# Zero columns of the scan's decay tiles cleared by VectorE behind the next state's scan, all embeddings in the prologue, and a new step order in both state-space phases

## The chip, the cores and the metric

The kernel runs on one core of one Trainium2 chip. The metric is the device time of one execution in microseconds. Five engines work side by side and meet only at semaphores: TensorE (PE, with its weight loads as PEld), VectorE (DVE), ScalarE (ACT), GpSimd (POOL), and SyncE (SP), which issues the DMAs.

## The reference

A batch of 64 images of 96x96x3 goes through a patch embedding and two residual layers. Cut to what the change touches:

```python
h = concat([class_embed, patches @ W.T + b]) + position_embed      # (64, 37, 192)
# layer 0, mixer, on layernorm(h); 384 channels, 16 states
xi, res = split(x @ W_in);  xi = silu(conv4(xi) + conv_b)
delta, B, C = split(xi @ W_x);  delta = softplus(delta @ W_dt + b_dt)
dA = delta * A;  dB_u = delta * xi * B
S = exp(suffix_sum(dA shifted by one))
y = sum_n( cumsum(dB_u * S) / (S + 1e-12) * C ) + xi * Dp
h = h + (y * silu(res)) @ W_out
# layer 0, expert part: 8 experts, the best 2 of each token
# layer 1, mixer: a forward and a backward mamba on layernorm(h), true recurrences
#   s = exp(dt * A) * s + dt * xc * B;  y = sum_n s * C
# layer 1, tree part: 21 nodes, 10 steps down per token
```

## The kernel before

The phases run one after another: `ratio_phase` (embedding and the first mixer, tiles named `a_...`), `expert_phase` (`b_`, `s_`, `e_`, `g_`), `mix_phase` (the two directions of the second mixer, tiles `c_...`), `tree_phase` (`d_`). The order of the work on every engine is written out by hand, engine by engine, with semaphores between them.

The 64 images are cut into 8 chunks of 8 images, 296 tokens each. In `ratio_phase` a unit is one chunk (8 units). In `mix_phase` a unit is one chunk in one direction (16 units, two to a chunk, called even and odd here). The 384 channels lie as three blocks of 128 partitions side by side, so a state's tile is 128x888.

A unit is a loop over 16 states, and every engine has its own loop `for s in range(STATES)`, into which the steps of the neighbouring units are hung: those of `front` (the next unit: projection `f_xi`, `f_gate`, convolution `f_conv`, `f_silu`, `f_dbl`, `f_dt`, softplus in `f_abs`, `logs`, `f_soft`, then `f_dx`, `f_suffix`), and those of `tail` (the last unit: `t_y`, `t_out`, `t_h`, `t_cent`, `t_mean`, `t_var`). The number at which a step stands, as in `if s == 11`, says before which state's work its engine does it. I call the work of state n on VectorE slot n.

For one state n of `ratio_phase`: ScalarE writes the decay tile `dec[n % 2]` in PSUM: one copy of a zero column (line 1383, so that the scan restarts at each image) and three exponentials (line 1386); then it writes `ratio[n % 4]` with three tanh (line 1398). GpSimd multiplies `dx` by a row of B (`b_product`, line 1054), `B_AHEAD` states ahead. VectorE scans (line 1535), multiplies by ratio plus one (line 1542), and for the 6 states outside `R_POOLED` also by the row of C (line 1547). For the 10 states in `R_POOLED` GpSimd does that (line 1059). TensorE adds the products up in `ps_y` (line 1117). There are two decay tiles, so `decay(x, n)` waits for the last VectorE product that read state n-2:

```python
if p in R_POOLED:
    act.wait_ge(s_rh, back * STATES + p + 1)
else:
    act.wait_ge(s_cdir, back * HD + R_DIRECT.index(p) + 1)
```

The embedding of chunk x+4 (`f_tok`, 12 matmuls of 96x288 a chunk, line 1132) stands at s == 14 of unit x on TensorE, and VectorE adds the position rows to it (`tokens`, lines 1485 and 1488) at s == 0 of the next unit. Four chunks are embedded ahead of the loop.

`mix_phase` is built alike, without ratio and suffix. Its decay tiles of states 6, 7, 10 and 11 (`SIDE_DECAY`) lie in SBUF (`side`), and their scans go from SBUF to SBUF; the others lie in PSUM. `DECAY_ORDER` is the order in which ScalarE makes them, with `f_xpad`, `f_graw`, `f_silu`, `f_soft` in between.

## Time and profile before

| | us |
|---|---|
| median of 3 timed runs (2445.9 to 2455.64) | 2447.6 |
| the profiled execution | 2430.31 |
| its span, first to last instruction | 2427.7 |
| granted TensorE clock, mean, as a share of full speed | 0.853 |
| prologue, up to the first scan of `ratio_phase` | 110.67 |
| the 8 units of `ratio_phase` | 638.33 |
| end of that phase, expert phase, start of `mix_phase` | 691.00 |
| the 16 units of `mix_phase`, nearly | 930.00 |
| rest | 57.70 |

The last five lines cut the span into stretches; busy times of each engine in them are in the section of rows. An engine's busy share in a stretch says how near it is to being the limit; the waits say which semaphore it stood at, and which engine gave it.

### The profile page before, as it was taken

The numbers are of one execution on the slowest core, as the hardware profiler recorded it, in microseconds if no ns is written. First come the engines' busy times: TensorE is split into PE (matmuls) and PEld (weight loads), VectorE is DVE, ScalarE is ACT, GpSimd is POOL, SyncE is SP. The second block draws the span as 40 slices with busy tenths as digits, with TensorE's granted clock in tenths as the row PEclk, the third lists the DMA queues.
The fourth block names the chain that finished last, engine by engine and source line by source line (L and its number), as shares of the span: only waits on it lengthen the run. The fifth ranks groups of instructions, "written<-read, shape, count | busy, mean of one in ns | idle before, by whom it ended". The sixth has DMA issues, their size and how long they took to land. (4 is left out here: it accounts for less than half of the span.)

```text
span 2427.7 us, 22610 instructions
## 1 busy us (share of the span) xinstructions
PE 1759.1 (72%) x6372; PEld 1101.1 (45%) x6373; DVE 1504.4 (62%) x1349; ACT 1181.2 (49%) x2618; POOL 1484.9 (61%) x784
## 2 busy tenths in 40 slices
PE   5577767866765009999980048888888888889876
PEld 3344434533433006777760034555555555555533
DVE  1278768777885002322322217998888888888894
ACT  0489669678972001111110026666666565656640
POOL 0477767777791760000007609999888888989890
PEclk9788989978886559999995567999999999989986
DMA  2322112121113810000001122222222222222211
GB/s 88 132 96 86 45 66 85 37 82 67 69 34 95 212 34 23 23 26 26 23 21 32 31 73 94 105 87 81 81 81 81 81 81 81 86 84 102 85 47 30
DMA packets 74580, 169.33 MB, mean 70 GB/s; under 512 B 21627, under 2 KB 43260, under 8 KB 74524
## 3 DMA queue, kind: packets, MB, share of 16 engines
q1 hardware_dynamic: 58140, 161.12, 20.2%
q0 software_dynamic: 16384, 7.55, 1.5%
q8 instruction: 25, 0.41, 0.1%
q14 instruction: 31, 0.25, 0.0%
HBM read 151.53 MB, written 16.83 MB: 69 GB/s over the span
## 5 line engine op out<-in xcount | busy, mean ns | idle before, releaser
L379 POOL TENSOR_TENSOR c_val<-c_dx,c_rows 128x888 f32<-128x888 f32 x256 | 552.5, 2186 | 15.9 <-PE c_ps_y L451 14.0
L451 PE MATMUL c_ps_y<-c_val,ident 128*128 128x444 f32 x1024 | 442.1, 579 | 78.6 <-DVE c_val L761 75.9
L756 DVE TENSOR_TENSOR_SCAN c_dec<-c_dec,c_val 128x888 f32<-128x888 f32 x192 | 384.7, 2004 | 54.0 <-ACT c_dec L678 47.5
L451 PEld LDWEIGHTS c_ps_y<-c_val,ident 128*128 128x128 f32 x1024 | 203.3, 203 | 275.8 <-issue 160.7
L1054 POOL TENSOR_TENSOR a_val<-a_dx,a_rows 128x888 f32<-128x888 f32 x128 | 263.3, 2069 | 22.5 <-PE a_ps_y L1117 21.8
L1117 PE MATMUL a_ps_y<-a_val,a_half_id 128*128 128x444 f32 x512 | 236.3, 609 | 52.8 <-DVE a_val L1547 36.8
L1535 DVE TENSOR_TENSOR_SCAN a_dec<-a_dec,a_val 128x888 f32<-128x888 f32 x128 | 256.7, 2006 | 27.2 <-ACT a_dec L1386 26.0
L2027 DVE TENSOR_TENSOR e_hid<-e_act_g,e_ps_gu 128x384 f32<-128x384 f32 x88 | 48.8, 554 | 332.3 <-ACT e_act_g L2009 329.8
L1059 POOL TENSOR_TENSOR a_val<-a_val,a_rows 128x888 f32<-128x888 f32 x80 | 165.0, 2062 | 142.0 <-DVE a_val L1542 141.6
L2103 POOL COPY g_idx<-b_slots 74x8 uint32 (+1 forms) x8 | 1.6, 201 | 366.4 <-ACTq L2077 366.3
L384 POOL TENSOR_TENSOR c_val<-c_val,c_rows 128x888 f32<-128x888 f32 x64 | 161.0, 2516 | 87.8 <-DVE c_val L756 87.8
L1398 ACT ACTIVATE a_ratio<-a_suffix,a_shift,a_half_a 128x296 f32<-128x296 f32 x384 | 213.5, 619 | 0.0
L761 DVE TENSOR_TENSOR c_val<-c_dec,c_rows 128x888 f32<-128x888 f32 x192 | 207.9, 1083 | 6.6
L2009 ACT ACTIVATE e_act_g<-e_ps_gu 128x384 f32<-128x384 f32 x88 | 43.2, 491 | 294.5 <-PE e_ps_gu L1956 294.5
L1117 PEld LDWEIGHTS a_ps_y<-a_val,a_half_id 128*128 128x128 f32 x512 | 107.7, 215 | 161.9 <-issue 89.2
L1386 ACT ACTIVATE a_dec<-a_delta,a_m_a 128x288 f32<-128x288 f32 x384 | 171.1, 486 | 0.0
L756 DVE TENSOR_TENSOR_SCAN c_val<-c_side,c_val 128x888 f32<-128x888 f32 x64 | 163.8, 2582 | 0.0
L675 ACT ACTIVATE c_dec<-c_zeros 128x24 f32<-128x24 f32 x192 | 35.9, 187 | 217.8 <-DVE c_val L761 212.9
L1956 PE MATMUL e_ps_gu<-b_w_gate,e_zxt 96*128 x352 | 129.7, 491 | 0.6 <-ACT e_zxt L2004 0.6
L1956 PE MATMUL e_ps_gu<-b_w_up,e_zxt 96*128 x352 | 129.2, 490 | 0.0
L678 ACT ACTIVATE c_dec<-c_delta,c_mf_a 128x288 f32<-128x288 f32 x288 | 128.3, 487 | 0.0
L678 ACT ACTIVATE c_dec<-c_delta,c_mb_a 128x288 f32<-128x288 f32 x288 | 128.3, 487 | 0.0
(260 smaller groups left out, 3094.6 us busy)
## 6 DMA issues: line engine op xcount, KB each, us to landing
c_rows<-rows SPq DMA_DIRECT2D x128, 592.0 KB, 5.0
a_rows<-rows SPq DMA_DIRECT2D x64, 592.0 KB, 4.5
a_xin<-in_x SPq DMA_DIRECT2D x8, 864.0 KB, 4.6
b_w_gate<-in_w_gate SPq DMA_DIRECT2D x8, 576.0 KB, 10.7
b_w_up<-in_w_up SPq DMA_DIRECT2D x8, 576.0 KB, 12.3
b_w_down<-in_w_down SPq DMA_DIRECT2D x8, 576.0 KB, 13.4
z_slots<-a_zero_row SPq DMA_DIRECT2D x1, 4224.0 KB, 18.7
e_zx<-z_slots SPq DMA_DIRECT2D x44, 96.0 KB, 1.9
```

The lines of the kernel that those rows point to most:

```text
L379: g.tensor_tensor(val[n % VALS][:, :, :], dx[x.buf][:, :, :], row(n, 0), ALU.mult).then_inc(s_val, 1)
L451: m = mm(ps_y[:, h, 0:YB], ident[:, :], v[:, h * YB:(h + 1) * YB], start=lead, stop=last)
L678: m = a(d[:, j * CI:(j + 1) * CI, rest], imgs(delta[x.buf][:, j, :])[:, :, rest], ACT.Exp, scale=x.b.a[:, at:at + 1])
L756: v_.tensor_tensor_scan(out, d, v, 0.0, ALU.mult, ALU.add).then_inc(s_scan, 1)
L761: v_.tensor_tensor(val[n % VALS][:, :, :], h, row(n, 1), ALU.mult).then_inc(s_cdir, 1)
L1054: g.tensor_tensor(val[n % VALS][:, :, :], dx[:, :, :], row(n, 0), ALU.mult).then_inc(s_val, 1)
L1059: g.tensor_tensor(v, v, row(n, 1), ALU.mult).then_inc(s_cpool, 1)
L1117: m = mm(ps_y[:, h, 0:YB], half_id[:, :], v[:, h * YB:(h + 1) * YB], start=lead, stop=last)
L1386: m = a(d[:, j * CI:(j + 1) * CI, 1:SEQ], delta[x % 2][:, j, :, 1:SEQ], ACT.Exp, scale=b.a[:, at:at + 1])
L1398: m = a(imgs(r[:, j * CT:(j + 1) * CT]), suffix[x % 2][:, j, :, 1:SEQ1], ACT.Tanh, scale=half_a[:, at:at + 1], bias=shift[:, :])
L1535: v_.tensor_tensor_scan(d, d, flat(val[n % VALS][:, :, :]), 0.0, ALU.mult, ALU.add).then_inc(s_scan, 1)
L1956: m = mm(ps_gu[h][:, g_, 0:HH], zxt[i][:, kk, :], w[:, bass.ds(e, 1), kk, h * HH:(h + 1) * HH].rearrange("p a n -> p (a n)"), start=(kk == ...
```

## The change

Parts, in `ratio_phase` where nothing else is said:

1. The zero column is no longer written by ScalarE. VectorE writes it with a memset (128x24 elements, line 1454 of the new kernel), and ScalarE's `decay(x, n)` waits for that memset alone (`s_free`). The memset for the tile that state s-1 leaves stands behind the scan of state s. Two memsets ahead of the loop clear both tiles for the first use.
2. All 8 chunks are embedded ahead of the loop. The input tiles `xin` (now two) share the storage of `ratio`; chunk 1 is loaded between the first weights, and chunks 2 to 7 as TensorE finishes with each tile. `f_tok` and `tokens` leave the loop.
3. The gate's projection comes after the convolution (it was ahead of it), and its silu reads PSUM; the raw copy `f_graw` goes. `f_silu` now also makes the ratios of states 6 and 7, between the silu of `xc` and that of the gate. `xc` has two buffers.
4. Steps move: on ScalarE `f_silu` from s == 5 to 4, `f_xdbl` 7 to 6, `f_abs` 9 to 8, `logs` 10 to 9, the square of `before` 8 to 10, that of `behind` 13 to 15; on VectorE `f_soft` 11 to 12, `f_suffix` and `t_h` 13 to 14, `t_cent`, `keep_var` and `t_store` 14 to 15; on GpSimd `f_dx` 12 to 13, the `norm_z` 13 to 11 and 12; on TensorE `f_conv` 3 to 1, `f_gate` 2 to 4, `f_dt` 8 to 7, `t_var` 14 to 15.
5. `R_AHEAD` goes from 3 to 2, and `B_AHEAD`, which both phases use, from 4 to 3.
6. In `mix_phase`: `DECAY_ORDER` makes the SBUF decays 6 and 7 one place earlier; `f_graw` stands behind the decay of state 4 instead of ahead of it; the square of `before` moves from state 9 to 13; on VectorE `cent` from 8 to 9, `f_soft` 11 to 12, `t_h` 13 to 14; on GpSimd `f_dx` 12 to 13.
7. The preset waits for one semaphore in place of two.

```diff
-DECAY_ORDER = (0, 1, 2, 3, 6, 4, 7, 5, 8, 9, 10, 11, 12, 13, 14, 15)
+DECAY_ORDER = (0, 1, 2, 6, 3, 7, 4, 5, 8, 9, 10, 11, 12, 13, 14, 15)
-B_AHEAD = 4
+B_AHEAD = 3
-R_AHEAD = 3
+R_AHEAD = 2
...
-                        if n == 4 and front is not None:
+                        if n == 5 and front is not None:
                             f_graw(front)
-                        if n == 9 and norm is not None:
+                        if n == 13 and norm is not None:
                             norm_sq(before, norm)
...
-            sp.dma_start(xin[:, :, :], t["x"][0]).then_inc(s_x, 16)
+            sp.dma_start(xin[0], t["x"][0]).then_inc(s_x[0], 16)
             sp.dma_start(w_tok[:, :, :], t["w_tok"]).then_inc(s_load, 16)
+            sp.dma_start(xin[1], t["x"][1]).then_inc(s_x[1], 16)
...
             def f_gate(f):
+                pe.wait_ge(s_xc, f * J + J)
+                project_in(f, 1, s_gp)
+
+            def f_conv(f):
                 pe.wait_ge(s_xpad, f + 1)
-                project_in(f, 1, s_gp)
-
-            def f_conv(f):
-                pe.wait_ge(s_graw, f + 1)
...
                 def front(self, f):
                     f_tok(0)
+                    f_tok(1)
                     f_mean(0)
-                    f_tok(1)
+                    f_tok(2)
                     pe.wait_ge(before.s_cent, 1)
                     f_var(0)
-                    f_tok(2)
+                    f_tok(3)
                     pe.wait_ge(before.s_kept, 1)
                     f_mean(1)
+                    f_tok(4)
                     pe.wait_ge(before.s_cent, 2)
                     f_var(1)
                     pe.wait_ge(before.s_kept, 2)
                     f_xi(f)
+                    f_tok(5)
+                    f_conv(f)
+                    f_tok(6)
                     f_gate(f)
-                    f_conv(f)
+                    f_tok(7)
                     f_dbl(f)
...
-            def f_silu(f):
+            def f_silu(f, between):
                 use_set("silu_and_others")
                 act.wait_ge(s_conv, f + 1)
                 for j in range(J):
-                    a(xc[:, j, :], ps_j(j), ACT.Silu, bias=b.col(V_CONVB, j)).then_inc(s_xc, 1)
-                act.wait_ge(s_graw, f + 1)
-                a(gate[f % 2][:, :, :], gate[f % 2][:, :, :], ACT.Silu).then_inc(s_gate, 1)
+                    a(xc[f % 2][:, j, :], ps_j(j), ACT.Silu, bias=b.col(V_CONVB, j)).then_inc(s_xc, 1)
+                between()
+                act.wait_ge(s_gp, f + 1)
+                a(flat(gate[f % 2][:, :, :]), ps_3, ACT.Silu).then_inc(s_gate, 1)
                 use_set("exp_and_others")
...
-                back, p = (x, n - 2) if n >= 2 else (x - 1, n + STATES - 2)
-                if back >= 0:
-                    if p in R_POOLED:
-                        act.wait_ge(s_rh, back * STATES + p + 1)
-                    else:
-                        act.wait_ge(s_cdir, back * HD + R_DIRECT.index(p) + 1)
+                act.wait_ge(s_free, x * STATES + n + 1)
                 d = seqs(dec[n % 2][:, 0:FLAT])
-                a(d[:, :, 0:1], zeros[:, :].unsqueeze(2), ACT.Copy)
...
+            def clear(n):
+                v_.memset(seqs(dec[n % 2][:, 0:FLAT])[:, :, 0:1], 0.0).then_inc(s_free, 1)
+
+            def clear_after(x, n):
+                if x + 1 == UNITS and n + 2 >= STATES:
+                    return
+                if n in R_POOLED:
+                    dve.wait_ge(s_rh, x * STATES + n + 1)
+                else:
+                    dve.wait_ge(s_cdir, x * HD + R_DIRECT.index(n) + 1)
+                clear(n)
...
                         scan(x, s)
+                        if s > 0:
+                            clear_after(x, s - 1)
+                        elif x > 0:
+                            clear_after(x - 1, STATES - 1)
                         times_ratio(x, s)
```

Order on VectorE in `ratio_phase`, states 2 and 3 of unit 0, before (a scan is printed as SCALAR_TENSOR_TENSOR; `a_dec0` and `a_dec1` are the two decay tiles; `a_s_dec` counts ScalarE's decays):

```order
L1535 SCALAR_TENSOR_TENSOR a_dec0<-a_dec0,a_val2 128x888 [waits a_s_dec,a_s_val]
L1542 SCALAR_TENSOR_TENSOR a_val2<-a_ratio2,a_dec0 128x888 [waits a_s_ratio,a_s_scan]
L1535 SCALAR_TENSOR_TENSOR a_dec1<-a_dec1,a_val3 128x888 [waits a_s_dec,a_s_val]
L1542 SCALAR_TENSOR_TENSOR a_dec1<-a_ratio3,a_dec1 128x888 [waits a_s_ratio,a_s_scan]
L1547 TENSOR_TENSOR a_val3<-a_dec1,a_rows1 128x888 [waits a_s_rh]
```

The same place now:

```order
L1539 SCALAR_TENSOR_TENSOR a_dec0<-a_dec0,a_val2 128x888 [waits a_s_dec,a_s_val]
L1454 MEMSET a_dec1 128x24 [waits a_s_rh]
L1546 SCALAR_TENSOR_TENSOR a_val2<-a_ratio,a_dec0 128x888 [waits a_s_ratio,a_s_scan]
L1539 SCALAR_TENSOR_TENSOR a_dec1<-a_dec1,a_val3 128x888 [waits a_s_dec,a_s_val]
L1454 MEMSET a_dec0 128x24 [waits a_s_rh]
L1546 SCALAR_TENSOR_TENSOR a_dec1<-a_ratio,a_dec1 128x888 [waits a_s_ratio,a_s_scan]
L1551 TENSOR_TENSOR a_val3<-a_dec1,a_rows1 128x888 [waits a_s_rh]
```

Before, the tile that a product had just left was ScalarE's at once; now it is handed over by a memset that stands one scan later.

Order on ScalarE around the silu of the next unit, unit 0, before (`a_s_rh` counts the products of line 1542, `a_s_graw` the raw copies of the gate):

```order
L1383 ACTIVATE a_dec0<-a_zeros 128x24 [waits a_s_rh]
L1386 ACTIVATE a_dec0<-a_delta0,a_m0_a 128x8x36 x3
L1398 ACTIVATE a_ratio3<-a_suffix0,a_shift,a_half_a 128x296 [waits a_s_rh]
L1398 ACTIVATE a_ratio3<-a_suffix0,a_shift,a_half_a 128x296 x2
L1326 ACT_TABLE_LOAD
L1329 ACTIVATE a_xc<-a_ps,a_m0_vec 128x296 [waits a_s_conv]
L1329 ACTIVATE a_xc<-a_ps,a_m0_vec 128x296 x2
L1331 ACTIVATE a_gate1<-a_gate1 128x888 [waits a_s_graw]
L1332 ACT_TABLE_LOAD
```

And now (`a_s_free` counts the memsets, `a_s_gp` the gate's projections on TensorE):

```order
L1375 ACTIVATE a_dec1<-a_delta0,a_m0_a 128x8x36 [waits a_s_free]
L1375 ACTIVATE a_dec1<-a_delta0,a_m0_a 128x8x36 x2
L1387 ACTIVATE a_ratio<-a_suffix0,a_shift,a_half_a 128x296 [waits a_s_rh]
L1387 ACTIVATE a_ratio<-a_suffix0,a_shift,a_half_a 128x296 x2
L1320 ACT_TABLE_LOAD
L1323 ACTIVATE a_xc1<-a_ps,a_m0_vec 128x296 [waits a_s_conv]
L1323 ACTIVATE a_xc1<-a_ps,a_m0_vec 128x296 x2
L1387 ACTIVATE a_ratio<-a_suffix0,a_shift,a_half_a 128x296 [waits a_s_rh]
L1387 ACTIVATE a_ratio<-a_suffix0,a_shift,a_half_a 128x296 x2
L1387 ACTIVATE a_ratio<-a_suffix0,a_shift,a_half_a 128x296 [waits a_s_rh]
L1387 ACTIVATE a_ratio<-a_suffix0,a_shift,a_half_a 128x296 x2
L1326 ACTIVATE a_gate1<-a_ps 128x888 [waits a_s_gp]
```

The two sets of tanh that belong to states 6 and 7 now stand between the silu of `xc` and the gate's, ahead of the decay of state 6.

## Rows read from the trace of the kernel before

**Rows 1.** Stretches: start:end, length, busy of PE PEld DVE ACT POOL, clock, DMA.

```profile
110.67:749.00 638.33, 463.98 (x1488) 273.85 (x1489) 496.75 (x383) 502.02 (x1058) 469.71 (x229) 0.85 0.20 69
...
1440.00:2370.00 930.00, 790.12 (x2738) 476.77 (x2737) 807.88 (x529) 575.36 (x1351) 806.98 (x373) 0.94 0.24 84
```

**Rows 2.** VectorE's waits, 110.67 to 749 us: total, times, longest.

```profile
DVE a_ps L1517 <- ACT a_lnx L1364: 47.4, 7, 6.8
DVE a_dec L1535 <- ACT a_dec L1386: 26.0, 10, 3.4
DVE h_all L1485 <- PE a_ps L1132: 25.5, 7, 5.6
DVE a_rstds L1513 <- PE a_ps L1104: 19.4, 4, 5.9
```

**Rows 3.** VectorE, timeline, unit 4: start, length, instruction.

```profile
457.93 2.01 DVE L1535 TENSOR_TENSOR_SCAN a_dec<-a_dec,a_val 128x888 f32<-128x888 f32 x1
460.96 2.01 DVE L1535 TENSOR_TENSOR_SCAN a_dec<-a_dec,a_val 128x888 f32<-128x888 f32 x1
...
465.13 2.00 DVE L1535 TENSOR_TENSOR_SCAN a_dec<-a_dec,a_val 128x888 f32<-128x888 f32 x1
```

**Rows 4.** ScalarE, timeline, unit 4.

```profile
465.37 1.33 ACT L1386 ACTIVATE a_dec<-a_delta,a_m_a 128x288 f32<-128x288 f32 x3
466.65 1.67 ACT L1398 ACTIVATE a_ratio<-a_suffix,a_shift,a_half_a 128x296 f32<-128x296 f32 x3
...
473.85 0.95 ACT L1331 ACTIVATE a_gate<-a_gate 128x888 f32<-128x888 f32 x1
...
488.87 1.28 ACT L1343 ACTIVATE a_ex<-a_ps,a_m_vec 128x296 f32<-128x296 f32 x3
...
493.20 0.17 ACT L1383 ACTIVATE a_dec<-a_zeros 128x24 f32<-128x24 f32 x1
...
496.27 1.28 ACT L1361 ACT_TABLE_LOAD   x1
...
501.32 0.19 ACT L1383 ACTIVATE a_dec<-a_zeros 128x24 f32<-128x24 f32 x1
```

**Rows 5.** TensorE, timeline, the gate's projection in unit 4.

```profile
457.95 3.33 PE L1148 MATMUL a_ps<-a_before_z,a_m_w_in 96*128 96x296 f32 x16 [1.02 <-ACT a_m_xpad L1319]
```

**Rows 6.** VectorE, timeline, slots 14 and 15 of unit 4; idle time ahead in brackets.

```profile
509.86 0.74 DVE L1557 TENSOR_TENSOR h_all<-h_all,a_ps 96x592 f32<-96x592 f32 x1
...
519.84 0.46 DVE L1513 COPY a_rstds<-a_ps 96x296 f32<-96x296 f32 x1 [5.53 <-PE a_ps L1104]
```

**Rows 7.** TensorE, timeline, prologue.

```profile
17.78 7.87 PE L1132 MATMUL a_ps<-a_xin,a_w_tok 128*96 128x288 f32 x24 [17.78 <-DVE a_m_skip L1471]
...
74.61 1.97 PE L1178 MATMUL a_ps<-a_xdbl,a_m_w_dt 12*128 12x296 f32 x8 [0.96 <-DVE a_before_z L1493]
```

**Rows 8.** VectorE, timeline, end of the prologue.

```profile
101.00 0.46 DVE L1513 COPY a_rstds<-a_ps 96x296 f32<-96x296 f32 x1 [11.36 <-POOL a_before_z L1064]
...
110.67 2.00 DVE L1535 TENSOR_TENSOR_SCAN a_dec<-a_dec,a_val 128x888 f32<-128x888 f32 x1
```

**Rows 9.** VectorE's waits, 1440 to 2370 us.

```profile
DVE c_ps L745 <- ACT c_lnx L664: 69.6, 16, 39.5
DVE c_dec L756 <- ACT c_dec L678: 47.5, 29, 4.2
DVE c_before_cent L740 <- PE c_ps L438: 16.8, 7, 2.4
```

**Rows 10.** Costliest groups: busy, mean ns of one, idle ahead and its releaser.

```profile
L379 POOL TENSOR_TENSOR c_val<-c_dx,c_rows 128x888 f32<-128x888 f32 x256 | 552.5, 2186 | 15.9 <-PE c_ps_y L451 14.0
...
L1054 POOL TENSOR_TENSOR a_val<-a_dx,a_rows 128x888 f32<-128x888 f32 x128 | 263.3, 2069 | 22.5 <-PE a_ps_y L1117 21.8
...
L384 POOL TENSOR_TENSOR c_val<-c_val,c_rows 128x888 f32<-128x888 f32 x64 | 161.0, 2516 | 87.8 <-DVE c_val L756 87.8
...
L756 DVE TENSOR_TENSOR_SCAN c_val<-c_side,c_val 128x888 f32<-128x888 f32 x64 | 163.8, 2582 | 0.0
```

More of the change, by code:

```diff
@@ L412, in main @@
                                 c_product(x, n)
-                        if s == 12 and front is not None:
+                        if s == 13 and front is not None:
                             f_dx(front)
@@ L793, in main @@
                             t_y(tail)
-                        if s == 8 and norm is not None:
+                        if s == 9 and norm is not None:
                             cent(before, norm)
-                        if s == 11 and front is not None:
+                        if s == 12 and front is not None:
                             f_soft(front)
-                        if s == 13 and tail is not None:
+                        if s == 14 and tail is not None:
                             t_h(tail)
@@ L846, in ratio_phase @@
         suffix = [sb(f"suffix{i}", [128, J, CI, SEQ1], F32) for i in range(2)]
-        xc = sb("xc", [128, J, CT], F32)
+        xc = [sb(f"xc{i}", [128, J, CT], F32) for i in range(2)]
         dx = sb("dx", [128, J, CT], F32)
@@ L881, in ratio_phase @@
         s_zero = sem("s_zero")
-        s_x = sem("s_x")
+        s_x = [sem(f"s_x{i}") for i in range(2)]
         s_tok = sem("s_tok")
@@ L992, in front @@
                 def front(self, f):
-                    load_x(1)
-                    load_x(2)
-                    load_x(3)
+                    for c in range(2, CHUNKS):
+                        load_x(c)
                     f_store(f)
@@ L1077, in main @@
                             c_product(x, s - 1)
-                        if s == 12 and front is not None:
+                        if s == 11 and x + 2 < UNITS:
+                            norm_z(before, x + 2)
+                        if s == 12 and x >= 2:
+                            norm_z(behind, x - 2)
+                        if s == 13 and front is not None:
                             f_dx(front)
-                        if s == 13 and x + 2 < UNITS:
-                            norm_z(before, x + 2)
-                        if s == 13 and x >= 2:
-                            norm_z(behind, x - 2)
                         if s + B_AHEAD < STATES:
@@ L1131, in f_tok @@
                     for k in range(PK):
[L1132 removed]
+                        m = mm(into[:, m_, 0:CPATCH], w_tok[:, k, m_ * DP:(m_ + 1) * DP], xin[c % 2][:, k, :],
                                start=(k == 0), stop=(k == PK - 1))
@@ L1255, in main @@
                                 f_mean(x + 3)
-                        if s == 8 and front is not None:
+                        if s == 7 and front is not None:
                             if x + 3 < UNITS:
@@ L1275, in main @@
                                 f_var(x + 3)
[L1276 to L1285 removed]
+                        if s == 15 and tail is not None:
+                            t_var(tail)
                 def last(self, x):
@@ L1407, in front @@
                     norm_sq(before, 1)
-                    for step in (f_xpad, f_graw, f_silu, f_xdbl, f_abs):
-                        step(f)
+                    f_xpad(f)
+                    f_silu(f, lambda: None)
+                    f_xdbl(f)
+                    f_abs(f)
                     logs(f, [(before, 1)])
@@ L1434, in main @@
                                 logs(front, norms)
-                        if s == 8 and x + 3 < UNITS:
+                        if s == 10 and x + 3 < UNITS:
                             norm_sq(before, x + 3)
-                        if s == 13 and tail is not None:
+                        if s == 15 and tail is not None:
                             norm_sq(behind, tail)
@@ L1443, in main @@
                         if s + R_AHEAD < STATES:
-                            ratios(x, s + R_AHEAD)
+                            if front is None or s + R_AHEAD not in (6, 7):
+                                ratios(x, s + R_AHEAD)
                         elif front is not None:
@@ L1569, in front @@
                     keep_var(before, 0)
+                    tokens(2)
                     f_cent(1)
-                    tokens(2)
+                    tokens(3)
                     keep_var(before, 1)
+                    for c in range(4, CHUNKS):
+                        tokens(c)
                     f_cent(2)
+                    dve.wait_ge(s_tokh, CHUNKS * 3)
+                    clear(0)
+                    clear(1)
                     f_soft(f)
@@ L1579, in main @@
                     for s in range(STATES):
-                        if s == 0 and x + 3 < UNITS:
-                            tokens(x + 3)
                         if s == 1 and tail is not None:
@@ L1585, in main @@
                             f_cent(x + 3)
-                        if s == 11 and front is not None:
+                        if s == 12 and front is not None:
                             f_soft(front)
-                        if s == 13:
+                        if s == 14:
                             if front is not None:
```

90 lines of the change are left out of this document (38 added, 52 removed).

## The prediction

> **What bounds the kernel now.** I read the stretches first. In the 638.33 us of the eight `ratio_phase` units no engine is near full: DVE 496.75, ACT 502.02, POOL 469.71, PE 463.98 [rows 1], 73 to 79%. So chains of waits set this stretch, and the place to read them is VectorE, which holds the scans in order. Its waits there [rows 2] are 47.4 us for the logarithm ahead of `f_soft`, 26.0 for decays, 25.5 for the embedding's matmuls, 19.4 for a variance. They are what the new step order can remove. In the 930 us of `mix_phase` DVE has 807.88 and POOL 806.98 [rows 1], 87% each; its DVE waits for ACT are smaller [rows 9].
>
> The pace inside a unit comes from the timeline. A state in `R_POOLED` takes VectorE 460.96 - 457.93 = 3.03 us, of which the scan is 2.01; the next one, which is multiplied on VectorE twice, 465.13 - 460.96 = 4.17 [rows 3]. ScalarE needs for a state three exponentials, 1.33, and three tanh, 1.67 [rows 4]. Both engines thus run at about 3.0 us a state, and this works only because the decay of state n+2 is made while VectorE scans state n+1.
>
> **The change, part by part.**
>
> *The clears.* ScalarE loses a copy of about 0.13 us a state, VectorE gains a memset of 128x24. No memset of that shape into PSUM is in the trace; the nearest row is ScalarE's own copy, 0.17 [rows 4]. Bounds: 0 (hidden in the scan's end) to 0.2; I take 0.1. That is not the price, however. The price is the place. The decay of state n+1 now waits for a memset that stands behind the scan of state n, so it starts when that scan ends, and the next scan can start only when it is done: 2.01 scan + 0.1 memset + 0.05 + 1.33 exponentials + 0.1 = 3.6 us from scan to scan. Queued behind the waiting decay on ScalarE are its ratios and every step of the next unit, and VectorE waits for all of them. So each slot becomes the longest of three paths:
> - A, VectorE alone: 3.03 + 0.1 = 3.13 (pooled), 4.27 (direct), plus its extra steps;
> - B, the handover: 3.6;
> - C, ScalarE: tanh until 1.5 after the scan's start, its extra steps, exponentials: 2.9 + extras.
>
> There are 10 pooled and 6 direct states. Steps without a row of their own are taken at the nearest one of their size: a VectorE pass over 128x888 at 1.0 (the rest of a pooled state, 3.03 - 2.01), a pass over 96x592 at 0.7 [rows 6], a ScalarE pass over 128x888 at 0.9 to 0.95 [rows 4]. Slot by slot for a middle unit: slot 0 has `t_y`, 4.1; slots 1, 4 and 8 are B, 10.8 together; slot 2 has the xpad copy (0.9) in C, 3.8; slots 3, 6 and 12 are direct, 12.8; slot 7 has `cent`, 3.8. Slot 9 has Abs to Identity on ScalarE, 493.20 - 488.87 = 4.33 [rows 4], so C = 7.2. Slot 10 has the logs with two table loads, 501.32 - 496.27 = 5.05 [rows 4], so C = 7.95. Slot 11 has `f_soft` on VectorE, two passes, 2.2: 5.3. Slot 13 has the suffix scan and `t_h`, 2.0 + 0.7: 5.8.
>
> Slot 5 is the large one. Ahead of the decay of state 6 ScalarE now does a table load 1.28, silu of `xc` (three pieces, like the exponentials) 1.2, then waits for the gate's projection, which starts only when `xc` is read out, 3.33 [rows 5] and 0.1 (the ratios of states 6 and 7, 3.2 us, fit under it), gate silu 0.95 [rows 4], table load 1.28: 8.2. C = 11.1, of which VectorE uses 3.1.
>
> Slot 14: `keep_var` needs mean, two sums, logits and variance on PE. Before, it came 519.84 - (509.86 + 0.74) = 9.2 us after `t_h` [rows 6]; VectorE now has one direct state and `cent` under it, so the slot is 9.2 + 0.5 = 9.8. Slot 15: the square of `behind` moves behind the next unit's first decay and ratios on ScalarE: 2.1 + 1.3 + 1.6 + 0.7 = 5.7 after the scan's start; then the variance, 1.2 (4 of the records of which the gate's projection has 16, with its start), and two hand-overs and a copy, 0.7: 7.6.
>
> Sum: 4.1 + 10.8 + 3.8 + 12.8 + 3.8 + 7.2 + 7.95 + 5.3 + 5.8 + 11.1 + 9.8 + 7.6 = 90.1 us. Unit 0 has no tail (80), unit 1 no logits (87), units 5 and 6 no further variance (88.5), unit 7 no front (69): 80 + 87 + 3 x 90 + 2 x 88.5 + 69 = 683. Before: 638.3 [rows 1], embeddings included. So +45, although the waits for the logarithm (47.4) and for the embedding (25.5) are all gone in this sum. Each microsecond of error in one slot of every unit is 8.
>
> *The prologue.* One chunk's embedding takes PE 7.87 us at first [rows 7], 7.5 later. Five more stand ahead of the first `f_dt` (chunks 3 to 7), 5 x 7.5 = 37.5, plus 2.5 for the load of chunk 1 that now shares the DMA engines with the weights; minus some 12 us in which PE waited for `xin`, `xpad` and the silu, and which the embeddings now fill. So `f_dt` ends about 28 later than before [rows 7]. Before, however, the first scan stood at 110.67 though the copy ahead of it was done at 101.5 [rows 8]: it waited for chunk 3's embedding, which is gone. The first scan comes at 101.5 - 2 (one B product fewer ahead) + 28 = 127.5: +17. The loads of chunks 2 to 7 lie under the matmuls. The last unit's end has a late variance, +3.
>
> *`mix_phase`.* The new positions remove most of three waits: for the logarithm, 69.6 - 39.5 = 30.1 (the 39.5 is the phase's start), for the mean 16.8, and about half of the 47.5 for decays, those of state 4 behind the gate's copy [rows 9]: 70 us if nothing takes their place. Something does. An SBUF-to-SBUF scan takes 2582 ns against 2.0 for one from PSUM [rows 10, 3], and GpSimd's products in this phase take 2186 and 2516 against 2069 where no such scan runs [rows 10]. So they exclude each other. GpSimd's work without that: 806.98 - 256 x 0.12 - 64 x 0.45 = 747; with 64 scans of 2.0, 875. The stretch can lose at most 55 of its 930 [rows 1], and only if GpSimd never waits for VectorE, which it did for 87.8 us [rows 10]. Of 0 to 55 I take 28.
>
> The Trainium skill (SBUF — State Buffer, section "Who interferes with whom") says that a VectorE instruction with two SBUF inputs contends with a GpSimd instruction that reads SBUF, and that the one issued first blocks the other fully. By that rule the three waits would come back as port waits once both engines are near full, as above; were there no such rule, `mix_phase` would give 70 and the whole would be about unchanged. The rows of this trace (2582 against 2004 ns) agree with it.
>
> The preset's single semaphore and R_AHEAD are worth nothing: with B as the pace ratios are made under the scan.
>
> **Sum.** +17 + 45 + 3 - 28 = +37 us. The profiled execution is 2430.3, so 2467; the timed median is 17 above it, 2447.6 + 37 = 2485 us.
>
> **Rivals.**
> 1. *`mix_phase` gives all it can.* For: the three waits are at places that move. Against: the exclusion. Then -70 instead of -28: 2447.6 + 65 - 70 = 2443, within 0.5%.
> 2. *The handover does not bind, faster.* ScalarE's decay would be done by the time VectorE has finished its product (1.0 us after the scan), and the removed waits stay removed: a unit is then 16 slots of A, 57, plus 9 of extra steps, about 66; 8 x 66 - 638 = -110, with -28 and +17: 2327. It decides at exponentials of under 1.0 us; the row has 1.33, and ScalarE's 4 to 8 us steps would also need a decay in hand, which the order doesn't leave. Little speaks for it.
> 3. *TensorE's clock.* The granted clock is 0.85 in this stretch [rows 1]. The gate's projection now follows a pause for the silu. If PE has fallen to 1.2 GHz there, 3.33 becomes up to 6.6, and slots 14 and 15 stretch too: 7 x 5 = +35: 2520.
> 4. *GpSimd too late in `mix_phase`.* With three products in hand instead of four, SBUF scans may stand behind its unbroken queue; one more wait of 2 us for half the 64 scans, in place of the gain: +65 + 64 - 0: 2575.
>
> **Chances.** Forecast 0.62, of which 0.03 reaches into no change and 0.02 below; rival 1 0.13 (0.06 same, 0.04 faster, 0.03 slower); rival 2 0.06 faster; rival 3 0.14; rival 4 0.05. What a measurement can tell from no change is 0.5%, 12 us. Together: faster 0.12, same 0.09, slower 0.79. The range must hold errors of 2 to 3 us in a unit of 90 (20 us) and 0 to 70 in `mix_phase`: 2438 to 2530.
>
> **What would show it.** Right: in `ratio_phase` pooled scans come 3.6 us apart instead of 3.03, VectorE's longest wait is for the decay of state 6, some 8 us in each of seven units, total waits for decays near 150 us instead of 26; no wait at `tokens`; none ahead of `f_soft`. The first scan is near 128. In `mix_phase` the waits at L745 and L740 shrink, and SBUF scans get longer than 2582 ns. Wrong: pooled scans still 3.1 apart, or a unit under 80 us.

## The result and the profile after

The changed kernel takes 2453.86 us (median of 19 runs), the kernel before 2446.28 (19 runs beside them): ratio 1.0032, 95% interval 1.0019 to 1.0045. That is 8 us more, where 37 more were forecast. Its profiled execution took 2448.24 us, 18 more than the profiled execution of before.

Two stretches, columns as in [rows 1]; the first holds the eight units of `ratio_phase`:

```profile
114.97:804.40 689.43, 458.82 (x1392) 266.04 (x1393) 502.40 (x496) 487.05 (x928) 472.62 (x231) 0.81 0.15 53
1440.00:2370.00 930.00, 793.05 (x2755) 488.61 (x2756) 806.53 (x559) 578.71 (x1349) 799.29 (x370) 0.90 0.25 87
```

The units went from 638.3 us to 689.4, with no engine busier than 73%. Cut by the first scan and the last product of each phase, the profiled executions are (the second profile of before is an experiment below):

| us | prologue | units | experts | mix | end | span |
|---|---|---|---|---|---|---|
| before | 110.7 | 638.4 | 713.8 | 910.2 | 54.6 | 2427.7 |
| before, second profile | 122.8 | 638.7 | 713.1 | 910.5 | 55.2 | 2440.3 |
| after | 115.0 | 689.4 | 710.3 | 878.1 | 53.4 | 2446.2 |

So the change has +51 in the units and -32 in `mix_phase`. The prologue is 4 us longer against the profile that the forecast was made from, and 8 shorter against another profile of the same kernel.

VectorE's waits in the units of after, against [rows 2] (waited for; total, times, longest):

```profile
DVE a_dec L1539 <- ACT a_dec L1375: 71.7, 52, 4.9
DVE a_dec L1539 <- POOL a_val L1050: 65.9, 7, 9.6
DVE a_rstds L1517 <- PE a_ps L1100: 35.1, 10, 4.8
```

The waits for the logarithm (47.4 us) and for the embedding (25.5) are gone; those of the scans are 137.6 instead of 26.0. The second line needs care: GpSimd is named, but ScalarE is what is late. VectorE and ScalarE in unit 4, states 3 to 6 (start, length; idle time ahead in brackets), against [rows 3, 4]:

```profile
475.57 2.02 DVE L1539 TENSOR_TENSOR_SCAN a_dec<-a_dec,a_val 128x888 f32<-128x888 f32 x1 [0.41 <-ACT a_dec L1375]
477.54 0.08 DVE L1454 MEMSET a_dec<- 128x24 f32 x1
477.62 1.08 DVE L1546 SCALAR_TENSOR_TENSOR a_val<-a_ratio,a_dec 128x888 f32<-128x888 f32 x1
479.23 2.02 DVE L1539 TENSOR_TENSOR_SCAN a_dec<-a_dec,a_val 128x888 f32<-128x888 f32 x1 [0.53 <-ACT a_dec L1375]
...
486.92 2.02 DVE L1539 TENSOR_TENSOR_SCAN a_dec<-a_dec,a_val 128x888 f32<-128x888 f32 x1 [0.41 <-ACT a_dec L1375]
...
499.63 2.02 DVE L1539 TENSOR_TENSOR_SCAN a_dec<-a_dec,a_val 128x888 f32<-128x888 f32 x1 [9.58 <-POOL a_val L1050]
```

```profile
488.45 1.28 ACT L1320 ACT_TABLE_LOAD   x1
489.75 1.30 ACT L1323 ACTIVATE a_xc<-a_ps,a_m_vec 128x296 f32<-128x296 f32 x3
490.93 3.26 ACT L1387 ACTIVATE a_ratio<-a_suffix,a_shift,a_half_a 128x296 f32<-128x296 f32 x6
495.96 0.91 ACT L1326 ACTIVATE a_gate<-a_ps 128x888 f32<-128x888 f32 x1 [1.77 <-PE a_ps L1146]
496.89 1.28 ACT L1327 ACT_TABLE_LOAD   x1
498.18 1.35 ACT L1375 ACTIVATE a_dec<-a_delta,a_m_a 128x288 f32<-128x288 f32 x3
```

The decay of state 6 ends at 498.18 + 1.35 = 499.53 and the scan starts at 499.63. Behind ScalarE's block of table, silu, six ratios, gate and table, the scan stands 9.58 us idle. Where nothing else is late, pooled scans come 3.5 to 3.7 us apart (479.23 - 475.57 = 3.66) where they came 3.03 apart before.

VectorE's waits in `mix_phase` of after, against [rows 9]:

```profile
DVE c_dec L756 <- ACT c_dec L678: 50.0, 22, 3.2
DVE c_ps L745 <- ACT c_lnx L664: 39.7, 1, 39.7
...
DVE c_before_cent L740 <- PE c_ps L438: 2.2, 1, 2.2
```

The logarithm's wait is only the phase's start now (69.6 before), the mean's 2.2 instead of 16.8, that for decays is where it was (47.5). The groups against [rows 10]:

```profile
L384 POOL TENSOR_TENSOR c_val<-c_val,c_rows 128x888 f32<-128x888 f32 x64 | 182.9, 2857 | 59.8 <-DVE c_val L756 59.8
...
L756 DVE TENSOR_TENSOR_SCAN c_val<-c_side,c_val 128x888 f32<-128x888 f32 x64 | 169.4, 2687 | 0.0
```

The SBUF-to-SBUF scan went from 2582 ns to 2687, and GpSimd's product beside it from 2516 to 2857.

### The profile page after: what moved, and what is told of

It reads as the page before. It is cut to its first block and busy times, and to the rows that moved or that the text cites. A ratio compares the mean times of both kernels' runs of the same rounds, so it can differ in the third digit from the quotient of the medians.

```text
span 2446.2 us, 22591 instructions
## 1 busy us (share of the span) xinstructions
PE 1765.2 (72%) x6372; PEld 1110.9 (45%) x6373; DVE 1519.5 (62%) x1477; ACT 1165.2 (48%) x2482; POOL 1493.2 (61%) x783
## 5 line engine op out<-in xcount | busy, mean ns | idle before, releaser
L379 POOL TENSOR_TENSOR c_val<-c_dx,c_rows 128x888 f32<-128x888 f32 x256 | 540.5, 2137 | 3.3 <-POOL c_dx L369 3.0
L451 PE MATMUL c_ps_y<-c_val,ident 128*128 128x444 f32 x1024 | 424.3, 561 | 20.6 <-DVE c_val L761 18.2
L1539 DVE TENSOR_TENSOR_SCAN a_dec<-a_dec,a_val 128x888 f32<-128x888 f32 x128 | 257.1, 2009 | 137.6 <-ACT a_dec L1375 71.7
L1113 PE MATMUL a_ps_y<-a_val,a_half_id 128*128 128x444 f32 x512 | 251.1, 637 | 65.6 <-DVE a_val L1551 49.9
L1050 POOL TENSOR_TENSOR a_val<-a_dx,a_rows 128x888 f32<-128x888 f32 x128 | 272.1, 2134 | 37.7 <-PE a_ps_y L1113 37.1
L384 POOL TENSOR_TENSOR c_val<-c_val,c_rows 128x888 f32<-128x888 f32 x64 | 182.9, 2857 | 59.8 <-DVE c_val L756 59.8
L1113 PEld LDWEIGHTS a_ps_y<-a_val,a_half_id 128*128 128x128 f32 x512 | 113.4, 227 | 180.9 <-issue 88.3
L756 DVE TENSOR_TENSOR_SCAN c_val<-c_side,c_val 128x888 f32<-128x888 f32 x64 | 169.4, 2687 | 0.0
```

The lines of the kernel that those rows point to most:

```text
L379: g.tensor_tensor(val[n % VALS][:, :, :], dx[x.buf][:, :, :], row(n, 0), ALU.mult).then_inc(s_val, 1)
L384: g.tensor_tensor(v, v, row(n, 1), ALU.mult).then_inc(s_cpool, 1)
L451: m = mm(ps_y[:, h, 0:YB], ident[:, :], v[:, h * YB:(h + 1) * YB], start=lead, stop=last)
L756: v_.tensor_tensor_scan(out, d, v, 0.0, ALU.mult, ALU.add).then_inc(s_scan, 1)
L1050: g.tensor_tensor(val[n % VALS][:, :, :], dx[:, :, :], row(n, 0), ALU.mult).then_inc(s_val, 1)
L1113: m = mm(ps_y[:, h, 0:YB], half_id[:, :], v[:, h * YB:(h + 1) * YB], start=lead, stop=last)
```

## The experiments

Times are ratios to runs of the kernel before on the same chip; a profile of each gives the stretches.

**The place of the clears, new order.** The changed kernel with each memset directly behind the state's last product, ahead of the next scan:

```diff
                         scan(x, s)
-                        if s > 0: clear_after(x, s - 1)
-                        elif x > 0: clear_after(x - 1, STATES - 1)
                         times_ratio(x, s)
                         if s not in R_POOLED:
                             c_product(x, s)
+                        clear_after(x, s)
```

> The changed kernel with one edit: the memset of a decay tile stands directly behind the last product of its state, ahead of the next state's scan. Theory (the handover behind the scan is what makes a middle unit 90 us long): pooled scans come 3.1 to 3.2 us apart again, VectorE's waits for decays fall from 138 us (71.7 and 65.9, the latter put down to GpSimd) to under 60, the eight units from 689 to about 600, the whole to 2350 to 2370 us. Rival (the long step of ScalarE between silu and gate is the price, and the place of the memset only gives the 0.45 us a pooled state): 36 us less than the changed kernel, about 2415. Second rival (the memset's own wait for the product right ahead of it costs VectorE 0.5 us a state): no gain at all.

Measured: 0.9867 (0.9839 to 0.9896); units 641.1 us, 48.3 less than after. That lies between the two, nearer the rival: pooled scans come 3.24 us apart, but the waits for decays fell to 86.2 us and not under 60, and the units are far from 600. The late place costs 48 us in the units.

**The place of the clears, old order.** The kernel before with VectorE's clears behind the next scan and ScalarE's copy gone; of the rest of the change only the preset's single semaphore:

```diff
-                a(d[:, :, 0:1], zeros[:, :].unsqueeze(2), ACT.Copy)
+                act.wait_ge(s_free, x * STATES + n + 1)
...
                         scan(x, s)
+                        if s > 0: clear_after(x, s - 1)
+                        elif x > 0: clear_after(x - 1, STATES - 1)
                         times_ratio(x, s)
```

> The kernel before with the clears alone moved to VectorE behind the next state's scan; embeddings, step order and the number of products in hand as before (the preset with one semaphore, as in the changed kernel). Theory: pooled scans 3.45 to 3.6 us apart, and ScalarE's steps of the next unit no longer hidden: some 8 to 10 us more in each unit, 2446 + 70 = 2516 us. Rival (most of ScalarE's steps were exposed before too, only the 0.45 us of a pooled state are new): 2446 + 36 = 2482.

Measured: 1.0244 (1.0212 to 1.0276); units 696.9, 58.5 over before: between theory and rival. And the same with the clears directly behind the product, as in the first experiment:

> The kernel before, with nothing changed but the zero columns: VectorE clears each directly behind the state's last product (not behind the next scan), ScalarE's copy is gone. Together with the run that clears late in the old order (units 697.0 us, 58.6 over before) it separates the engine of the clear from its place. Theory: all of the loss is the place, so the units stay at 630 to 642 us (before 638.4) and the ratio is 0.995 to 1.001; ScalarE's busy time falls by the 128 copies. Rival: 128 clears in VectorE's chain cost what they hold up, about 0.14 us each, so the units come out at 655 us and the ratio at 1.006.

Measured: 1.0014 (0.9999 to 1.0029); units 648.4, between theory (630 to 642) and rival (655). So the late place costs 696.9 - 648.4 = 48.5 us in the old order and 689.4 - 641.1 = 48.3 in the new one. The two are alike in sum and not in make-up. Added over the eight units, from scan start to scan start, slots 3, 6 and 10 have 18.9, 9.1 and 10.4 of it in the old order; in the new one slots 5, 9 and 15 have 18.9, 11.2 and 16.7, and slot 13 gives 8.5 back (see the last section). Moving the clear to VectorE costs 10.0 of its own even in the good place.

**ScalarE's copies kept.** The changed kernel, all of it but the clears, which are ScalarE's again:

```diff
-                act.wait_ge(s_free, x * STATES + n + 1)
+                ...                                     # the waits of before
+                a(d[:, :, 0:1], zeros[:, :].unsqueeze(2), ACT.Copy)
```

> The changed kernel with the zero columns as before: ScalarE's copy ahead of each decay, no memset on VectorE; the embeddings in the prologue, the step order and the mix_phase of the change stay. Theory: the pieces add. The early clears cost 10.0 us in the old order (648.4 against 638.4 us) and 2.7 with the new order (641.1), so the embeddings and the step order are worth -7.3 in the units, and without any clears on VectorE the units come at 631 us, mix 878 to 883, the prologue 112 to 116: time about 2400, ratio 0.981 to 0.985, the fastest of all. Rival: the pieces don't add, and the early clears were what the new order needed, as ScalarE is the late engine there: units 638 to 650, ratio 0.986 to 0.990.

Measured: 0.9786 (0.9739 to 0.9833), 2388.96 us: the fastest of all, faster than either kernel. Units 620.5, prologue 113.1, `mix_phase` 882.1. Its waits in `ratio_phase` still have one large entry:

```profile
DVE a_dec L1536 <- ACT a_dec L1384: 97.4, 22, 9.6
```

The units are 10 us shorter than the theory said: the early clears cost 641.1 - 620.5 = 20.6 in the new order, not 2.7. Counted from this kernel, the sum of the units is: order and embeddings 638.4 to 620.5 (-17.9), clears on VectorE +20.6, their late place +48.3, together +51.0.

**`mix_phase` alone.** The kernel before with all of the change's `mix_phase`:

> The kernel before with the changes to mix_phase alone (the decays' order, the raw gate copy, the steps of VectorE and GpSimd one state later, three products in hand instead of four); the first mixer as before. Theory (the two phases add up, the stretch of mix_phase gives 32 us by the profile): 2446 - 32 = 2414 us, ratio 0.987. Rival (the gap between a difference of 18 us in the profiled executions and of 8 in the timed ones is a larger gain here): 2404, ratio 0.983.

Measured: 0.9872 (0.9840 to 0.9904), mix 878.2 us. The gain is real and whole without the rest. Then with the early clears:

> The change's mix_phase (878 us against 910) together with the early clears on VectorE in the old order of ratio_phase, embeddings left where they were. Theory: the two add, so mix 878 us, units 630 to 642 us, time about 2405 us, ratio 0.983 to 0.988; if the early clears gain in the old order this is the fastest of all. Rival: the clears cost 16 us in the units: ratio 0.993.

Measured: 0.9878 (0.9846 to 0.9910); mix 881.8, units 648.4. The stretches add within 4 us. The ratio lies in the theory's range and its interval leaves out the rival's 0.993, but the units missed the theory's 630 to 642, by the same 10 us as in the run before.

**Which part of `mix_phase`.** First the decays' table only:

```diff
-DECAY_ORDER = (0, 1, 2, 3, 6, 4, 7, 5, 8, ...)
+DECAY_ORDER = (0, 1, 2, 6, 3, 7, 4, 5, 8, ...)
```

> The kernel before, with only the table of the decays' order in mix_phase changed (6 and 7 one place earlier each), and nothing else of the phase. Theory: the 69.6 us that VectorE waits for decays in this phase are mostly for the two side decays, so this one line brings most of the 32 us: mix 880 to 890 us, ratio 0.989 to 0.992. Rival: the gain comes from the other moves (the gate's copy, the squares of the norm, the four steps of VectorE and GpSimd moved by one slot): mix 905 to 912 us, ratio 0.998 to 1.001.

Measured: 0.9996 (0.9980 to 1.0011), mix 911.5: nothing; the theory fell. It had also misread [rows 9]: the 69.6 us there are waits for the logarithm, those for decays are 47.5. Then the steps of VectorE and GpSimd only (`f_soft` 11 to 12, `cent` 8 to 9, `t_h` 13 to 14, `f_dx` 12 to 13, `B_AHEAD` 3 in this phase):

> The kernel before, and of mix_phase's changes only the places of VectorE's and GpSimd's steps (soft 12, mean's difference 9, sum into h_all 14, the step product 13 with three products in hand instead of four); decays' order, gate copy and norm's square stay. Theory: 30 us of VectorE's waits for the logarithm end here, as soft stands one state later than ScalarE's logarithm, and that is most of the 32 us: mix 880 to 890, ratio 0.988 to 0.992. Rival: without the square's move ScalarE stays late and the wait turns into one for decays: mix 900 to 910, ratio 0.996 to 1.000.

Measured: 0.9966 (0.9938 to 0.9995), mix 904.0, as the rival had it. Its waits of VectorE show where the 30 us went:

```profile
DVE c_dec L757 <- ACT c_dec L679: 65.3, 43, 4.2
DVE c_dec L757 <- POOL c_val L380: 25.7, 11, 6.5
DVE c_ps L746 <- ACT c_lnx L665: 39.5, 1, 39.5
```

The logarithm's 30 us and the mean's 17 are gone, and 37 came back ahead of the scans (65.3 + 25.7 against 47.5 and the 6.5 that before has in one wait at the phase's start). Scan by scan, 18.7 of them are at state 0 and 15.3 at state 9. At state 9 the timeline shows why: `cent` now stands in slot 9, ScalarE's square waits 2.39 us for it, and the square stands ahead of the decay of state 9. Last, ScalarE's square for the norm only:

```diff
-                        if n == 9 and norm is not None:
+                        if n == 13 and norm is not None:
                             norm_sq(before, norm)
```

> The kernel before, and of mix_phase's changes only ScalarE's square for the norm, moved from ahead of the ninth decay to behind the softplus, ahead of the thirteenth. Theory of the steps' places: 0.7 us earlier logarithm in each of 15 units, so at most -10: mix 900 to 910, ratio 0.996 to 1.000. Rival: this is what makes the logarithm late: mix 880 to 890, ratio 0.988 to 0.992.

Measured: 1.0013 (0.9987 to 1.0038), mix 917.3, outside what either side expected. So the three parts give +1, -6 and +7 us, and with the gate's copy, moved by one decay and never tried alone, all four together -32. Both waits that the steps alone had added are gone with all four, the one at state 9 because the square no longer stands ahead of that decay. What took away the one at state 0, and how much of the -32 needs the gate's copy, stays open.

The traces do show what the copy's place does. VectorE's scan of state 4 and ScalarE's silu ahead of the decay of state 8, before (the first three rows), and the same silu and the scan of state 8 after:

```profile
1818.36 0.91 ACT L635 ACTIVATE c_gate<-c_ps 128x888 f32<-128x888 f32 x1 [2.80 <-PE c_ps L472]
1820.65 2.02 DVE L756 TENSOR_TENSOR_SCAN c_dec<-c_dec,c_val 128x888 f32<-128x888 f32 x1 [1.94 <-ACT c_dec L678]
1825.99 1.30 ACT L641 ACTIVATE c_xc<-c_ps,c_mb_vec 128x296 f32<-128x296 f32 x3 [1.29 <-PE c_ps L490]
...
1864.16 1.31 ACT L641 ACTIVATE c_xc<-c_ps,c_mb_vec 128x296 f32<-128x296 f32 x3 [4.07 <-PE c_ps L490]
1869.18 2.02 DVE L756 TENSOR_TENSOR_SCAN c_dec<-c_dec,c_val 128x888 f32<-128x888 f32 x1 [2.75 <-ACT c_dec L678]
```

Before, the copy waits 2.80 us for its projection with the decay of state 4 behind it, and VectorE waits at state 4 in every unit that has a next one, 37.2 us in all. The runs with one part each still have that wait (36.4, 37.2 and 41.3 us). With all parts it is 0, but ScalarE then comes to the silu earlier and waits there for the convolution, and state 8 has 41.9 us where it had 2.8.

**The prologue.** The kernel before, unchanged, once more:

> The kernel before once more, for a second profile. The profiled execution of before lay at 2430.3, 16 us under the median of its 19 timed runs, that of the changed kernel 6 under its own. Theory (that execution was a quick one, in a stretch that the change doesn't touch): a profile near 2440 to 2446 whose two mixers have the same lengths (638.4 and 910.2) within 2 us and whose expert phase differs by 3 us or more. Rival: the mixers themselves vary by 5 us and more, and the difference of 18 us between the two profiles can't be laid to stretches.

Measured: profiled at 2442.10 us, units and mix within 0.3 us of the first profile. The theory had the wrong stretch: the expert phase differs by 0.7 us, the prologue by 12, 122.8 us against 110.7. TensorE in this second profile; the first row answers to the first of [rows 7], the two projections (L1148) to [rows 5], whose 3.33 us both took in the first profile:

```profile
18.12 8.54 PE L1132 MATMUL a_ps<-a_xin,a_w_tok 128*96 128x288 f32 x24 [18.12 <-DVE a_m_skip L1471]
31.13 8.88 PE L1132 MATMUL a_dec<-a_xin,a_w_tok 128*96 128x288 f32 x24 [2.60 <-DMA a_xin<-in_x]
44.40 9.06 PE L1132 MATMUL a_dec<-a_xin,a_w_tok 128*96 128x288 f32 x24 [3.40 <-DMA a_xin<-in_x]
...
57.97 6.40 PE L1148 MATMUL a_ps<-a_before_z,a_m_w_in 96*128 96x296 f32 x16 [0.55 <-DVE a_rstds L1513]
65.39 6.40 PE L1148 MATMUL a_ps<-a_before_z,a_m_w_in 96*128 96x296 f32 x16 [1.02 <-ACT a_m_xpad L1319]
```

Same instructions, nearly the same gaps (2.60 and 3.40 us against 2.81 and 3.34, 1.02 in both), longer matmuls. The windows 17 to 55 us, and 53 to 73 (first profile) or 55 to 85 (second), say why; first profile:

```profile
17.00:55.00 38.00, 28.14 (x90) 16.98 (x91) 6.46 (x20) 2.72 (x6) 1.42 (x1) 0.91 0.20 70
53.00:73.00 20.00, 16.03 (x77) 11.78 (x76) 0.46 (x1) 6.54 (x8) 0.00 (x0) 1.00 0.03 14
```

and second:

```profile
17.00:55.00 38.00, 29.72 (x84) 17.66 (x84) 5.18 (x18) 2.02 (x5) 1.42 (x1) 0.82 0.15 49
55.00:85.00 30.00, 24.82 (x76) 17.92 (x77) 1.62 (x5) 7.11 (x9) 0.00 (x0) 0.66 0.07 28
```

The third number from the right is the granted clock: in the projections' stretch 1.00 (2.4 GHz) in one profile and 0.66 in the other, a mixture with 1.2 GHz. To test this, throwaway matmuls went into TensorE's gaps of the kernel before, into a bank not yet in use (0.34 us each; `fill(8)` ahead of the second embedding, and so on):

```diff
+                    fill(8)
                     f_tok(1)
                     ...
+                    fill(27)
                     pe.wait_ge(s_soft, 2)
                     f_var(2)
+                    fill(36)
                     pe.wait_ge(before.s_kept, 3)
                     f_tok(3)
```

First with more of them, 164 in all:

> The kernel before with throwaway matmuls in TensorE's idle stretches of the prologue (164 of 128x96 by 192 columns into a bank that is not in use yet), nothing else. Two profiles of the kernel before differ by 12 us in the prologue alone (110.7 and 122.8 us), with the same order of work: its first projections took 3.33 us each in one and 6.40 us in the other. Theory: this is TensorE's clock, which falls between the embeddings in some executions and not in others; with TensorE kept busy the projections take 3.3 us and the embeddings about 6.0 us each time, the prologue is 105 to 112 us, and the median falls by 6 to 14 us (ratio 0.994 to 0.997). Rival: the prologue's length is set by the loads, or the fall comes anyway: it stays at 110 to 123 us plus what the filler delays, ratio 1.000 to 1.004.

Measured: 1.0004 (0.9979 to 1.0030), prologue 121.1. Up to the time step's projection (76.09 us) TensorE ran as fast as in the short profile, then the filler itself, 16.49 + 19.66 us long, held the last embedding back. The total is in the rival's range, but by the filler's own length; up to 76 us the rows are as the theory said. With 95, the sizes above:

> The filler again, sized to the gaps: 95 throwaway matmuls in place of 164. In the last run each took 0.34 us of TensorE (two records of 0.17), so the two long stretches ran on for 36 us where the gaps held 23, and gave back what the clock had gained: until then TensorE had run as in the shorter of the two profiles of before (the time step's projection at 76.1 us, against 74.6 and 86.8). Theory: it is the clock; projections 3.3 us, prologue 105 to 111 us in the profile, ratio 0.994 to 0.997. Rival: the first scan hangs on something else and stays at 118 to 123 us: ratio 0.999 to 1.001.

Measured: 0.9937 (0.9913 to 0.9961), 2429.49 us; prologue 106.6, units and mix as before (638.4 and 911.8). TensorE, against the rows just shown:

```profile
31.47 6.06 PE L1132 MATMUL a_dec<-a_xin,a_w_tok 128*96 128x288 f32 x24 [0.25 <-DMA a_xin<-in_x]
...
42.44 6.06 PE L1132 MATMUL a_dec<-a_xin,a_w_tok 128*96 128x288 f32 x24 [0.99 <-DMA a_xin<-in_x]
...
53.01 3.33 PE L1152 MATMUL a_ps<-a_before_z,a_m_w_in 96*128 96x296 f32 x16 [0.55 <-DVE a_rstds L1525]
```

and the window of its first matmuls:

```profile
17.00:55.00 38.00, 34.72 (x143) 24.41 (x144) 6.41 (x20) 2.72 (x6) 1.43 (x1) 1.00 0.21 70
```

Busy 34.72 of 38 us instead of 29.72, at a granted clock of 1.00 instead of 0.82. Useless work made the kernel 15 us faster, so the prologue's 12 us between the profiles are TensorE's clock, and it stays up here while TensorE is kept busy. The timed runs agree: of those of the kernel before beside this one, the three with a mean granted clock of 0.839 took 2450.2 to 2455.1 us, the two with 0.852 took 2422.9 and 2428.8, and the twelve with filler have 0.852 to 0.860. One thing stays open: the very first embedding takes 7.9 to 9.0 us in all these profiles, at a granted clock that reads 1.00.

## Why the prediction was wrong

The mechanism of the units held, the size of the whole did not: the change costs 8 us, not 37, and the time, 2453.9, lies in the range but 31 below the forecast. The interval is on the slower side, but within the 0.5% that the prediction calls no change, and to that it gave a chance of only 0.09.

**The step that failed: the prologue's term.** "Five more ... 5 x 7.5 = 37.5" gave a first scan at 127.5 us. It came at 114.97. TensorE in the prologue of after, against [rows 7]:

```profile
20.47 8.63 PE L1130 MATMUL a_ps<-a_ratio,a_w_tok 128*96 128x288 f32 x24 [20.47 <-DVE a_m_skip L1475]
28.93 5.98 PE L1130 MATMUL a_dec<-a_ratio,a_w_tok 128*96 128x288 f32 x24
...
49.40 5.99 PE L1130 MATMUL a_dec<-a_ratio,a_w_tok 128*96 128x288 f32 x24
...
90.39 1.80 PE L1176 MATMUL a_ps<-a_xdbl,a_m_w_dt 12*128 12x296 f32 x8 [0.96 <-DVE a_before_z L1497]
```

An embedding costs 5.99 us once TensorE works without a gap, not 7.5: 7.5 was the price of one behind a pause, with the clock between its levels (the granted clock is 0.78 and 0.80 in the two of before, 1.00 from the second embedding to `f_dt` in after). That is 5 x 1.5 = 7.6 of the miss, and the two embeddings that were there before went from 7.75 and 7.52 to 5.98 and 5.99, 3.3 more. `f_dt` is 15.8 later, not 28; the last 1.3 of that miss are some 2 us more of filled gaps than the 12 taken off, less the 0.8 by which the first embedding grew. The rest of the step was right: 101.5 - 2 + 15.8 = 115.3. I had priced the added matmuls and not what they do to the clock of those around them.

**The base.** I took the 17 us between profile (2430.3) and median as overhead that any execution has. The larger part of it, 120.0 - 110.7 = 9.3, was the prologue: the nine profiles of kernels with the old prologue order and no filler have 110.7, 117.5, 119.9, 120.0, 120.7, 122.5, 122.8, 122.8 and 123.3 us (mean 120.0), and the one of [rows 7, 8] was the shortest. The three with the embeddings in front have 115.0, 113.9 and 113.1. So against a usual execution this part of the change brings -6, not +17. Sum with that: -6 + 51 - 32 = +13, beside the measured 7.6 (an interval of 4.6 to 11). The rest is not traced; it is less than what the expert stretch moves between profiles (709.7 to 718.8 us).

**The units.** Forecast 683 us, measured 689.4. Slot by slot, from one scan's start to the next, in unit 4:

| slot | 0 | 2 | 3 | 5 | 7 | 9 | 10 | 11 | 13 | 14 | 15 | unit |
|---|---|---|---|---|---|---|---|---|---|---|---|---|
| forecast | 4.1 | 3.8 | 4.3 | 11.1 | 3.8 | 7.2 | 7.95 | 5.3 | 5.8 | 9.8 | 7.6 | 90.1 |
| after | 5.1 | 3.7 | 4.2 | 12.7 | 3.7 | 7.2 | 8.0 | 5.2 | 5.7 | 10.2 | 7.5 | 92.1 |
| clears early | 4.2 | 3.2 | 4.4 | 9.5 | 4.0 | 6.1 | 8.0 | 5.3 | 7.5 | 9.9 | 4.7 | 85.4 |

The slots 1, 4, 6, 8 and 12 are 3.5, 3.5, 4.2, 3.5 and 4.2, as forecast within 0.1. Slot 5 was 1.6 short: when `xc` is read out at 491.05, TensorE is in eight sum matmuls until 492.7, so the gate's projection starts late; I had it start at once. Slot 0 had a wait for the last sum (1.02) that I left out. Unit 7 went the other way, 64.1 and not 69. Waits for decays were forecast near 150 us and are 137.6; none stands at the embeddings' copies in the units or ahead of `f_soft`.

**`mix_phase`.** Forecast -28, measured -32, but the -28 was a choice between 0 and 55, and its nearness is in part luck. The three waits went as read: the logarithm's 30.1, the mean's 16.8, and 37.2 for decays at state 4, behind the gate's copy (half of 47.5 was forecast). But 39 us for decays came back at state 8, so their total didn't halve (47.5 to 50.0). The prediction had GpSimd's port eat the gain; most of what came back is ScalarE's lateness, which it did not name. From first scan to last product VectorE's waits fell from 100.9 to 62.3 us and its busy time rose from 808.7 to 814.6, -38.6 + 5.9 = -32.7, which is the measured 32. The exclusion is in the 5.9: SBUF scans went from 2582 to 2687 ns, 64 x 0.105 = 6.7 us. GpSimd's product beside them got longer too, 64 x 0.341 = 21.8 us, but its 256 other products shorter (2186 to 2137 ns, 12.5 us), and its length is not in VectorE's sum.

**The rivals.** The handover binds (48.3 and 48.5 us for its place alone), so the second fell. The third fell: the gate's projection took 3.23 us in unit 4, at a granted clock of 1.00; but TensorE's clock did decide, one stretch earlier and in the other direction. The fourth fell with the mix at 878. The first has the right neighbourhood for the time (2443) by the wrong sum: `mix_phase` gave 32, not 70.

## What to carry over

A clear between two engines costs what its place holds up, not its own length: a memset of 0.08 us, put behind one instruction more, cost 48 us over 128 states, most of it in the slots where the other engine has a block of work ahead of its answer (5, 9 and 15 in the new order, 3, 6 and 10 in the old). Before a sum rests on a stretch with gaps on TensorE, look at the granted clock of that stretch and at a second profile; filling the gaps may be worth more than the work moved. And a total of waits hides what moves inside it: 47.5 and 50.0 us for decays looked like no change, while one wait of 37 had gone and another of 39 had come. Nor need the moves of single steps add: three parts of one reordering gave +1, -6 and +7 us, together with a fourth, not tried alone, -32.
